# Straight-line steps, reordered first loads and a split wait in a fused mixing and low-rank expert layer

**Profiler page.** One profiled execution on the slowest core, in us unless ns is written; L12 is line 12 of the kernel. 1 busy time (PEld: TensorE's weight loads), 2 busy tenths in 40 slices (PEclk: granted clock), 3 DMA queues, 4 the chain that ended last, 5 costly groups with the idle time before them and its releaser, 6 DMA issues.

```text
span 170.7 us, 4063 instructions
## 1 busy us (share of the span) xinstructions
PE 165.0 (97%) x1273; PEld 160.9 (94%) x1273; DVE 144.9 (85%) x604; ACT 59.0 (35%) x160; POOL 10.2 (6%) x20
## 2 busy tenths in 40 slices
PE   8789999999999999999999999999999999999992
PEld 5578999999999999999999999999999999999991
DVE  4167889888999999989999899989999899998883
ACT  3564887777631222222222112222212221222210
POOL 7365000000000000000000000000000000000000
PEclk9999999999999999999999999999999999999999
DMA  2980023333323334342333234333333233331105
GB/s 50 301 267 6 0 63 111 90 116 119 119 69 125 123 127 123 123 123 91 104 114 102 83 123 123 123 123 123 121 99 99 94 101 100 123 123 65 61 0 184
DMA packets 12057, 18.49 MB, mean 108 GB/s; under 512 B 2752, under 2 KB 3392, under 8 KB 12048
## 3 DMA queue, kind: packets, MB, share of 16 engines
q1 hardware_dynamic: 11376, 17.33, 31.4%
q10 hardware_dynamic: 576, 1.05, 1.9%
q0 software_dynamic: 96, 0.00, 0.0%
HBM read 9.98 MB, written 8.39 MB: 108 GB/s over the span
## 4 chain that ended last, share of the span: by engine, by line
PE 91%; DMA 5%; DVE 1%; ACTq 0%; issue 0%; DVEq 0%
PE ps L631 61%; PE ps L620 17%; PE ps L641 4%; PE ps L642 4%; DMA w_nat<-in_L_ffn_W_base_dram 4%; PE ps L647 2%; DMA cond_sb<-in_cond_dram 1%; PE ps L611 1%; PE ps L552 1%; PE ps L604 1%; ACTq L266 0%; DVE o_sb L482 0%; DVE o_sb L485 0%; PE ps L655 0%; PE ps L699 0%
## 5 line engine op out<-in xcount | busy, mean ns | idle before, releaser
L631 PE MATMUL ps<-wT_hi,y_hi 128*128 128x328 f32 (+1 forms) x256 | 50.0, 317 | 0.0
L631 PE MATMUL ps<-wT_hi,y_lo 128*128 128x328 f32 (+1 forms) x256 | 44.9, 297 | 0.0
L631 PE MATMUL ps<-wT_lo,y_hi 128*128 128x328 f32 (+1 forms) x256 | 44.8, 297 | 0.0
L631 PEld LDWEIGHTS ps<-wT_lo,y_hi 128*128 128x128 f32 x256 | 37.8, 188 | 0.0
L631 PEld LDWEIGHTS ps<-wT_hi,y_lo 128*128 128x128 f32 x256 | 37.7, 188 | 0.0
L631 PEld LDWEIGHTS ps<-wT_hi,y_hi 128*128 128x128 f32 x256 | 36.5, 190 | 0.6 <-DVE o_sb L485 0.2
L620 PE MATMUL ps<-agg_bd,x_sb 128*128 (+1 forms) x256 | 33.8, 275 | 0.0
L310 ACT ACTIVATE y_hi<-ps 128x512 fp32r<-128x512 f32 x32 | 19.2, 599 | 36.1 <-PE ps L620 36.0
L620 PEld LDWEIGHTS ps<-agg_bd,x_sb 128*128 128x128 f32 x256 | 31.3, 191 | 0.1
L456 DVE SCALAR_TENSOR_TENSOR xb<-w_sum,agg_b,x_sb 128x512 f32<-128x512 f32 x32 | 23.7, 747 | 0.1
L429 DVE TENSOR_TENSOR y_lo<-ps,y_hi 128x512 fp32r<-128x512 f32 x32 | 21.9, 684 | 1.5 <-ACT y_hi L310 1.5
(11 more groups left out here) (96 smaller groups left out, 138.7 us busy)
## 6 DMA issues: line engine op xcount, KB each, us to landing
x_sb<-in_x_dram SPq DMA_DIRECT2D x32, 256.0 KB, 2.7
out_dram<-o_sb SPq DMA_DIRECT2D x31, 256.0 KB, 2.0
w_nat<-in_L_ffn_W_base_dram ACTq DMA_DIRECT2D x4, 256.0 KB, 5.5
out_dram<-o_sb SPq DMA_DIRECT2D x2, 128.0 KB, 2.0
w_sb<-in_L_cond_W_dram SPq DMA_DIRECT2D x2, 64.0 KB, 2.1
ga_nat<-in_L_ffn_A_dram SPq DMA_DIRECT2D x1, 128.0 KB
b_nat<-in_L_ffn_B_dram SPq DMA_DIRECT2D x1, 128.0 KB, 6.5
cond_sb<-in_cond_dram SPq DMA_DIRECT2D x1, 64.0 KB, 2.0
```

Source lines behind the costliest of these rows:

```text
L631: last = nc.tensor.matmul(out, y[:, k % 2, c], w[:, c, cols], start=(term == 0 and c == 0), stop=(term == 2 and c == C - 1))
```

**Timings so far.**

- median of 3 runs: 173.72 us
- lowest, highest: 172.89, 176.69 us
- the profiled execution: its own time: 172.47 us
- its span in the profile: 170.7 us
- TensorE busy: 165.0 us (97%)
- VectorE busy: 144.9 us (85%)
- ScalarE busy: 59.0 us (35%)
- GpSimd busy: 10.2 us (6%)
- chain that ended last, by engine: PE 91%, DMA 5%, DVE 1%
- DMA part of that chain on `w_base`: 4%
- granted TensorE clock: 9 in each of the 40 slices

**Computes.**

```python
h = gelu(embedding @ W0 + b0)
h = gelu(h @ W1 + b1)
att = softmax(h @ W2 + b2)                         # (128, 8)
agg_w = einsum('bk,koi->boi', att, weight)         # (128, 32, 32)
agg_b = att @ bias_k                               # (128, 32)
y = einsum('boi,bih->boh', agg_w, x) + agg_b[:, :, None]

gate_probs = softmax(y @ gate_W.T)                 # 8 experts
weights, sel = top_k(gate_probs, 2)                # normalised over the two
w_dense = zeros(T, 8).add(weights at sel)
h = einsum('td,erd->ter', y, A) * (w_dense[:, :, None] * 2.0)
out = x + y @ W_base.T + einsum('ter,eor->to', h, B)
```

**Patch.** The loads of `w2` and `b2` move from SyncE's and GpSimd's queue to the head of ScalarE's. SyncE waits for the third quarter of W (`w_in[TURNS[2]]`, quarter 1) before it issues tile 1 of `x`, B, and tiles 2 and 3 of `x`. The four loops over groups of tiles (SyncE, ScalarE, VectorE, TensorE) are written out. In TensorE's step, the wait for both additions of the tile two before becomes a wait for the first addition (high columns), and the wait for the second comes behind the transpose.

```diff
--- before.py
+++ after.py
@@ -175,13 +175,13 @@
             sp.dma_start(cond_sb[:], cond).then_inc(cond_in, 16)
             sp.dma_start(w0_sb[:], w0).then_inc(w0_in, 16)
             sp.dma_start(w1_sb[:], w1).then_inc(w1_in, 16)
-            sp.dma_start(w2_sb[:], w2).then_inc(w2_in, 16)
             sp.dma_start(mix_ko[:], mix_w.rearrange("(c k) o i a -> (k o) c (i a)", c=KC)).then_inc(ko_in, 16)
             sp.dma_start(ga_nat[0:ER, :], lora_a.rearrange("e r d -> (e r) d")).then_inc(ga_in, 16)
             sp.dma_start(ga_nat[ER:GA, :], gate_w).then_inc(ga_in, 16)
             sp.dma_start(x_sb[:, 0], x_tiles[0]).then_inc(x_in[0], 16)
             sp.dma_start(mixb_k[:], mix_b).then_inc(mixb_in, 16)
             sp.dma_start(mix_k[:].rearrange("p o i -> p (o i)"), mix_w.rearrange("k o i a -> k (o i a)")).then_inc(mix_in, 16)
+            sp.wait_ge(w_in[TURNS[2]], 16)
             sp.dma_start(x_sb[:, 1], x_tiles[1]).then_inc(x_in[1], 16)
             sp.dma_start(b_nat[:].rearrange("p e q r -> p e (q r)"),
                          lora_b.rearrange("e (p q) r -> p e (q r)", q=C)).then_inc(b_in, 16)
@@ -200,7 +200,7 @@
 
             for k in range(SLOTS):
                 step(k, k, k == 0, False, False)
-            with sp.Fori(1, GROUPS - 1) as g:
+            for g in range(1, GROUPS - 1):
                 for k in range(SLOTS):
                     step(g * SLOTS + k, k, False, False, False)
             for k in range(SLOTS):
@@ -223,7 +223,6 @@
             nc.gpsimd.affine_select(out=ident[:], in_=ident[:], compare_op=ALU.not_equal, fill=1.0, base=0,
                                     pattern=[[-1, P]], channel_multiplier=1).then_inc(ident_ready, 1)
             pool.dma_start(b1_col[:], b1.rearrange("(p a) -> p a", a=1)).then_inc(b1_in, 16)
-            pool.dma_start(b2_row[:], b2.rearrange("(a k) -> a k", a=1)).then_inc(b2_in, 16)
 
             nc.gpsimd.memset(ones[:], 1.0).then_inc(ones_ready, 1)
             nc.gpsimd.memset(ga[:], LOW).then_inc(ones_ready, 1)
@@ -259,6 +258,8 @@
         @block.scalar
         def _(act):
 
+            act.dma_start(b2_row[:], b2.rearrange("(a k) -> a k", a=1)).then_inc(b2_in, 16)
+            act.dma_start(w2_sb[:], w2).then_inc(w2_in, 16)
             act.wait_ge(warm_ready, 1)
             nc.scalar.activation(warm[:], warm[:], ACT.Gelu)
             act.wait_ge(cond_in, 16)
@@ -368,7 +369,7 @@
 
             for t in range(2, 2 * SLOTS):
                 step(t, t % SLOTS, False)
-            with act.Fori(2, GROUPS - 1) as g:
+            for g in range(2, GROUPS - 1):
                 for k in range(SLOTS):
                     steady(g * SLOTS + k, k)
             for k in range(SLOTS - 1):
@@ -529,7 +530,7 @@
 
             for k in range(SLOTS):
                 step(SLOTS + k, k, 1, False, False, k == 0, ((0,), (0, 1), (1,), (1, 2))[k])
-            with dve.Fori(2, GROUPS - 1) as g:
+            for g in range(2, GROUPS - 1):
                 for k in range(SLOTS):
                     step(g * SLOTS + k, k, g, False, False, False, (2,))
             for k in range(SLOTS - 2):
@@ -658,9 +659,10 @@
             def step(t, k, turn, spread_done=None):
 
 
-                pe.wait_ge(out_ready, t - 1)
+                pe.wait_ge(half_ready, t - 1)
                 base(t, k, ps[:, OB + k % 2, 0:HALF + GA], slice(HALF, WIDE), lo_known=True).then_inc(ga_done, 1)
                 turn_hs(t - 1, (k - 1) % SLOTS)
+                pe.wait_ge(out_ready, t - 1)
                 out, cols = ps[:, OA + k % 2, 0:HALF], slice(0, HALF)
                 base(t, k, out, cols, range(2))
                 lora(t - 1, (k - 1) % SLOTS, OA + (k - 1) % 2, OB + (k - 1) % 2)
@@ -718,7 +720,7 @@
             step(3, 3, 0)
             for k in range(SLOTS):
                 step(SLOTS + k, k, 1, fourth_done if k == 2 else None)
-            with pe.Fori(2, GROUPS - 1) as g:
+            for g in range(2, GROUPS - 1):
                 for k in range(SLOTS):
                     step(g * SLOTS + k, k, g)
             for k in range(SLOTS - 2):
```

**Predicted.** Loads bound the start up to about 12 us, then TensorE, busy without a break at about 4.7 us per tile. 173.7 - 1.3 (start) - 0.4 (steps) = 172.0 us, range 170.6 to 173.7.

**Effect.** Runs of this kernel differ in the TensorE clock that is granted in the start; the ratio and its interval compare the runs that are left when the most disturbed ones of either kernel are taken out, which for the changed kernel are 170.9, 171.14 and 171.62 us, all at a mean clock of 0.998 or more, and for the kernel before 172.82 to 173.72 us, with no clock on record.

A forecast was written before the change was run, and what follows sets the result against it.

The forecast's parts named there:

- 1.3 us in the start: Start: TensorE reaches the transposes of W's third quarter at about 8.8 us, 1.3 us earlier, and later work moves along.
- 0.4 us in the steps: TensorE's steps: the wait for the second addition, 0.22 us at one step and about as much two steps later, goes.
- The third quarter of W ends the wait: Start: TensorE's wait is for W's third quarter, until 10.12 us before; changed, the quarter lands at about 8.6.
- holding 0.6 MB back brings it 1.5 us sooner: Start loads: holding 0.6 MB of x and B saves 1.8 us at 325 GB/s, against W issues about 0.3 us later.
- The softmax comes 0.5 us sooner once b2 is early: Start: softmax no longer waits 1.22 us for b2; second table load ends at 7.24, att_k at about 8.1, not 8.59.
- the loops nothing: The four loops written out: the period is 4.70 us in loop and written-out steps alike, so unrolling brings 0.
- the feared waits for instructions: Strongest way to slower: an engine runs dry once in each five former loop rounds, 1 us each; 177 us; chance 0.05.
- The later W issues: ScalarE's queue: two issues of about 0.4 us each precede its table load, so W's issues start about 0.3 us later.

**Why the prediction held in its sum and not in its parts.**

The forecast was 172.0 us, 1% less, from 1.3 us in the start and 0.4 us in the steps. The compared runs give 1.2% less, 2.0 us. The sum came near by luck in its larger part: the start gave less than forecast, and the clock, which the forecast had no term for, made up the difference.

- **Main cause.** The 2.0 us are direct work of 0.8 to 1.0 us and, for the rest, TensorE's clock. *The direct work:* with nine more idle products (results unused) ahead of the softmax logits in both kernels, so that both run at full clock, the kernel before has a median of 172.28 us and the changed one of 171.51: 0.77 us. Without them, the three executions of the changed kernel that were compared have spans of 169.1 to 169.8 us, and three of the kernel before at full clock, measured apart, 170.2 to 170.7: 1.0 us between the means (a fourth, of 174.4 us at a clock of 0.999, is left out). *The clock:* these idle products alone took the kernel before from a median of 175.17 us to 172.28, and all ten runs had a clock of 0.996 to 1.000; of 40 runs without them three had one as high. So TensorE's idle time in the start is what brings the half clock. *The comparison:* the changed kernel's three compared runs all had a clock of 0.998 or more. Those of the kernel before took 172.82 to 173.72 us; less the 1.8 us that its profiled execution took beyond its span, that is an estimate of 171.0 to 171.9 us, 0.3 to 1.2 us above the 170.7 of that execution at full clock. So full clock is set against a clock that was mostly lower, and the medians of all runs (173.85 changed, 173.47 before) show no gain.
- **Does the change bring the full clock more often?** The counts point that way and do not show it. A clock of 0.996 or more was seen in four of seven executions of the changed kernel (one of them took 2 us or more longer than the others, for a reason not seen), in six of eighteen runs of kernels with only load edits, in none of twelve with only the step edits and in three of 40 of the kernel before. But with only x and B held back two of four runs had it, though b2 is as late there and TensorE waited 1.85 us in the profiled one. That a shorter wait before the logits is the way in which the loads help is argued, not shown. Nor is the split of the 2.0 us measured in one run; the difference has an interval of 0.7 us to either side. The forecast took its starting time from the median, 173.7 us, and its terms from a profile at full clock from end to end, and had no term for the clock between them; that is a step that failed.
- **The third quarter of W ends the wait, and holding 0.6 MB back brings it 1.5 us sooner.** This failed. The quarter did come at about 9.0 us in the changed kernel's profile, where SyncE's wait for it ends, and not at 8.6, and it was not what the start hung on. In the profile before, TensorE waited 0.5 us for that quarter at 10.12 us. But with only w2 and b2 moved, and x and B issued early as before, its transposes ran at 9.33 with no wait, and in the kernel before with more idle products they ran at 9.79 with no wait. The kernel with both load edits and the one with only w2 and b2 moved have the same spans at full clock, 169.9 to 170.0 us. Holding x and B back alone gave 170.1 and 170.2 us at full clock, against 170.2 to 170.7 of the kernel before. It is worth nothing that was measured in direct work. One wait of 0.5 us in one execution was read as the bound of a stage whose landings vary by as much from run to run.
- **The softmax comes 0.5 us sooner once b2 is early.** The wait for b2 did go, but the 0.5 us did not come: `att_k`, the attention after the softmax, starts at 8.46 us with only w2 and b2 moved, at 8.70 in the changed kernel and at 8.75 in it with more idle products, against 8.59 in the profile before. The forecast took the second Gelu at 5.58 as given. In the profile that it read b1 had landed at about 5.1, and the Gelu waited for TensorE's product. In the changed kernel's profile b1 lands at 6.4 and the Gelu waits 1.56 us for it; the table load behind it ends at 8.09, and only then can the exponential run. With only the steps changed, where the first loads are untouched, the Gelu waits 1.6 us for b1 as well. So b1 can be this late without the change, and taking b2 away uncovered it. In the changed kernel with more idle products the chain of the start runs from b1 through the Gelu and the table load to `att_k`.
- **1.3 us in the start.** Mis-sized: 0.16 us between the two kernels at full clock with equal idle products, and 0.69 us between the profiled executions of the kernel with only w2 and b2 moved and of the kernel before, both at full clock. Without the idle products, the kernels with load edits have spans of 169.9 to 170.2 us at full clock, against 170.2 to 170.7 of the kernel before, so 0 to 0.8 us.
- **0.4 us in the steps, the loops nothing.** The 0.4 us was a little small: 0.53 us between the two kernels with idle products, 0.50 with the step edits alone. The 20 former loop tiles take the same time to 0.04 us written out, and the feared waits for instructions, 1 us for each loop round, did not show: TensorE's period stays 4.70 us. No run shows that price.
- **The later W issues.** Forecast as a loss of 0.3 us; ScalarE's table load did move from 0.75 to 1.69, but W was issued at 2.54 in place of 2.77, while the table load still ran to 2.97: issues on that queue do not stand behind it. No loss. TensorE's weight load then waits 0.25 to 0.36 us for W's second quarter at 8.0 to 8.3 us, which the forecast did not have.

How the clock is read. In the changed kernel's profile TensorE stood idle from 5.74 to 6.85 us, waiting for b1, and the granted clock was 0.50 from about 8.1 to 14.9 us. The products that spread the attention took 0.86 us, against 0.61 in the profile before, and those of the mixing matrices 2.01 us against 1.10. The first block on y came at 16.32, where the changed kernel with nine more idle products, at full clock, had it at 13.65: 2.7 us for one such stretch. The Trainium skill, page "TensorE: Matmul & The Clock Gate", Part 1, says that "the default state is throttled, and activity releases the throttle"; the traces agree in that the clock falls to its lower level after TensorE stood idle and comes back while it works. They also show that a like idle time need not bring it: in the profile before TensorE stood from 5.87 to 7.09, 1.22 us, and kept the full clock. With both load edits alone it stood 1.01 us and the clock was half from 7.0 to 13.8 us; with x and B held back alone 1.85 us, and half from 7.9 to 14.7; with the step edits alone 2.04 us, and half from 7.0 to 17.2.

On GpSimd's queue b1 landed 2.8 to 4.1 us and b2 3.9 to 4.4 us after its issue in these traces; w2 (4 KB) took 2.0 to 2.2 us, on SyncE's queue as on ScalarE's. The Trainium skill, page "DMA: Bandwidth & Descriptors", section "Latency and other measured facts", gives GpSimd's path a first byte at about 1 us and that of SyncE and ScalarE one at about 600 ns, which is of the same sign and smaller than what is seen here.

**What to carry to other kernels.**

Before a gain is sized from a wait in the start of a kernel, look at the granted clock of several runs: a wait of TensorE that is filled can be worth more in clock than in its own length (2.9 us of the median here), and a few idle products test that cheaply. When two times are compared, look first whether the runs on either side had the same clock. Where several small loads land at nearly the same time, removing the last of them buys only the distance to the next one, and a wait of half a microsecond for a load in one execution does not show which load is the last in most of them. A semaphore that stands for two writes can be split by the bank that is needed first; it paid exactly where the trace had a stall, and nowhere else.

**What the runs showed of the hardware.**

- Most spans lie on levels by the mean granted clock, about 171.6 us at 0.99, 173.3 at 0.98 and 174.6 at 0.97, against 170.4 at 0.997: each further hundredth of the mean costs 1.2 to 1.7 us of a span of 170. Single runs leave the levels: 174.4 us at 0.999 in the kernel before, 171.8 at 0.997 in the changed one, and 236.3 at 0.647 with the step edits alone.
- An idle product more can make a kernel faster: nine of them, 2.06 us for all twelve, moved the logits back by 0.3 us and took 2.9 us off the median.
- Writing out five rounds of four tiles raised the instructions that the chip loads from 5 and 4 to 10 and 7 packets and moved TensorE's time by less than 0.05 us.
